# Nine rows of matmuls without a use are left out of the last cross attention stage of a decoder layer

**Profiler page.** The page is one execution under the profiler, slowest core; times in us unless marked ns, Lnnn a source line. Parts: engine busy times, 40 slices in busy tenths (PEclk is TensorE's granted clock), DMA queues, the critical chain, the costliest instruction groups (busy, mean ns, idle before and its releaser), DMA issues.

```text
span 430.8 us, 7968 instructions
## 1 busy us (share of the span) xinstructions
PE 379.1 (88%) x2708; PEld 275.2 (64%) x2709; DVE 240.7 (56%) x609; ACT 147.9 (34%) x179; POOL 153.2 (36%) x231
## 2 busy tenths in 40 slices
PE   6999869999989999899999889805899999999970
PEld 6755548666567656686656587804577777777760
DVE  3472337855467854577653477497225565555561
ACT  2335621445443345414445301070323323233220
POOL 2052211123241132341122650063405666666652
PEclk9899999999999999999999899955569999999995
DMA  8940000000050000120000490010101111110000
GB/s 261 375 170 2 2 31 20 1 2 2 2 195 0 0 0 0 49 97 0 0 0 0 135 344 17 2 49 12 50 2 30 50 45 42 41 56 27 23 20 0
DMA packets 19139, 23.18 MB, mean 54 GB/s; under 512 B 1912, under 2 KB 16022, under 8 KB 19120
## 3 DMA queue, kind: packets, MB, share of 16 engines
q1 hardware_dynamic: 14800, 16.61, 11.5%
q0 software_dynamic: 2208, 4.21, 3.2%
q10 hardware_dynamic: 2112, 2.11, 1.4%
HBM read 19.58 MB, written 5.12 MB: 57 GB/s over the span
## 4 chain that ended last, share of the span: by engine, by line
PE 62%; DVE 17%; issue 6%; ACT 6%; POOL 5%; DMA 2%; ACTq 0%; DVEq 0%; POOLq 0%
PE bank L631 10%; PE s_banks L702 8%; PE bank L717 8%; PE s_banks L951 7%; PE bank L974 7%; PE bank L772 4%; ACT at_space L486 4%; PE bank L962 3%; PE s_banks L747 2%; PE s_banks L956 2%; POOL at_space L349 2%; PE bank L616 2%; DMA tok<-x_rows,take 2%; POOL out L441 1%; DVE mx L1159 1%
## 5 line engine op out<-in xcount | busy, mean ns | idle before, releaser
L486 ACT ACTIVATE at_space<-s_banks 128x2048 f32<-128x2048 f32 x40 | 75.2, 1879 | 90.9 <-PE s_banks L702 90.9
L349 POOL TENSOR_SCALAR_AFFINE_SELECT at_space<-at_space 128x512 f32<-128x512 f32 (+1 forms) x56 | 38.4, 700 | 121.7 <-ACT at_space L486 121.7
L702 PE MATMUL s_banks<-qk_space 32*128 32x128 f32 (+3 forms) x512 | 45.8, 460 | 1.7 <-ACT at_space L486 1.2
L717 PE MATMUL bank<-at_space,batch_space 128*32 128x128 f32 (+3 forms) x512 | 39.5, 451 | 4.1 <-POOL at_space L349 3.8
L717 PEld LDWEIGHTS bank<-at_space,batch_space 128*32 128x32 f32 x512 | 15.4, 112 | 30.4 <-issue 18.2
L702 PEld LDWEIGHTS s_banks<-qk_space 32*128 32x128 f32 x512 | 22.4, 184 | 14.6 <-issue 5.9
L441 POOL DMA_INDIRECT out<-tok,put x23 | 24.0, 1042 | 18.9 <-POOL put L426 18.9
L1101 DVE COPY batch_space<-bank 128x512 f32<-128x512 f32 x16 | 11.1, 691 | 32.8 <-PE bank L717 32.8
L360 POOL TENSOR_TENSOR rstd<-ve,half 128x2 f32<-128x2 f32 x16 | 11.3, 707 | 46.7 <-DVE ve L1123 46.6
L550 ACT ACTIVATE tok<-s_banks 128x512 f32<-128x512 f32 x23 | 13.8, 600 | 38.9 <-PE s_banks L956 38.9
L616 PE MATMUL bank<-ident 128*128 128x128 f32 x170 | 25.2, 308 | 1.6 <-POOL ident L323 1.6
(11 more groups left out here) (209 smaller groups left out, 859.6 us busy)
## 6 DMA issues: line engine op xcount, KB each, us to landing
w_lo<-in_L_ffn_W SPq DMA_DIRECT2D x1, 4096.0 KB, 16.9
at_space<-in_L_ffn_W SPq DMA_DIRECT2D x1, 4096.0 KB, 15.7
x_rows<-xr ACTq DMA_DIRECT2D x4, 514.0 KB, 3.3
tok<-in_x SPq DMA_DIRECT2D x4, 512.0 KB, 4.5
tok<-in_ctx SPq DMA_DIRECT2D x4, 512.0 KB, 4.6
xr<-in_x SPq DMA_DIRECT2D x4, 512.0 KB, 3.5
out<-tok,put POOLq DMA_INDIRECT x23, 2.5
at_space<-in_L_attn_Wq SPq DMA_DIRECT2D x1, 256.0 KB, 2.9
```

Source lines behind the costliest of these rows:

```text
L349: ins = nc.gpsimd.affine_select(out=diag, in_=diag, compare_op=ALU.is_ge, fill=zero, base=0, pattern=[[0, diag.shape[1]], [1, P]], channel ...
L486: nc.scalar.activation(at[:, unit % 5 * STRIPS:(unit % 5 + 1) * STRIPS, :], s_space[:], ACT.Square, scale=float(F) ** -0.5).then_inc(s_tak ...
L702: last = nc.tensor.matmul(s_bank[a][:, col:col + L - j * P], k_all[rows, chunk, j * P:(j + 1) * P], q_of[parity][rows, chunk, j * P:L], st ...
L717: last = nc.tensor.matmul(av_bank[32 * a:32 * a + 32, j * P:L], v_ext[:, j, head_of(hg, a), :], at[:, unit * STRIPS + a, col:col + L - j * ...
```

**Timings so far.**

| what | before |
|---|---|
| time, median of 3 runs | 428.56 us (427.27 to 431.17) |
| the profiled execution's own time | 432.58 us |
| its span | 430.8 us |
| TensorE (PE) busy | 379.1 us, 88% |
| VectorE (DVE) busy | 240.7 us, 56% |
| ScalarE (ACT) busy | 147.9 us, 34% |
| GpSimd (POOL) busy | 153.2 us, 36% |
| fillers of L616, whole kernel | 25.2 us busy, 170 records |
| mean granted TensorE clock | 0.935 |

**Computes.**

```python
x = _layernorm(x + _L0_attn_ref(x, ...))        # causal, weights (q.k)**2, 16 heads
x = _layernorm(x + _L0_xattn_ref(x, ctx, ctx, ...))
x = _layernorm(x + _L0_ffn_ref(x, ...))         # top 1 of 8 experts, gelu, times the gate
# cross attention, per sequence:
score = jnp.einsum('bqd,bkd->bqk', Q, K) / jnp.sqrt(dk)   # keys from x, queries and mask causal
soft_score = jax.nn.softmax(score, axis=-1)
return jnp.einsum('bqk,bkd->bqd', soft_score, V)          # values from ctx
# router:
logits = x_red @ wg_n.T
```

**Modification.** All nine calls of `keep_clock` between the loop and the router are taken out, 60 matmuls by their arguments. The calls at the start of the kernel and ahead of the experts stay.

```diff
             sums_done = heads_T(ROUNDS, GROUPS - 1)
-            keep_clock(5)
             wait_emptied(sums_done)
             o_done = transposed(o_n)
-            keep_clock(4)
             wait_emptied(o_done)
             to_rows(w_o, yT)
-            keep_clock(12)
             half_done = keys(ROUNDS, 0)
-            keep_clock(4)
             cross_scores(half_done, [0, 1])
             last_key = keys(ROUNDS, 1)
-            keep_clock(4)
             exps = cross_scores(last_key, [2, 3])
             done = probs_T(exps, 0)
-            keep_clock(5)
             cross_out(0, done)
             done = probs_T(exps, 1)
-            keep_clock(8)
             cross_out(1, done)
             rows_T(ROUNDS, 0)
-            keep_clock(14)
             rows_done = rows_T(ROUNDS, 1)
-            keep_clock(4)
             logits(rows_done)
```

**Forecast.** No single engine was taken as the bound: TensorE and VectorE alternate on one chain. A clock loss of 6.3 us less 1 us saved gave 5.3 us more, 433.8 us, with a range from 427.5 to 440 us.

**Effect.** Slower: a run takes 1.9% more time than it did.

The kernel got slower. Without the nine rows it takes 437.53 us (median of 4 runs, 436.32 to 438.03); the kernel before took 428.89 us beside it (4 runs, 427.27 to 431.17), 8.6 us less. The ratio is 1.0193, with a 95% interval from 1.014 to 1.0246. Executions over 1.5% slower than the fastest of their kernel, as the traced one of the kernel before, are left out of the ratios in this document, so that these need not be the ratio of the two medians beside them. The profiled execution took 437.04 us, with a span of 435.3 us and a mean granted clock of 0.918 in place of 0.935.

A forecast was written before the change was run, and what follows sets the result against it.

The forecast's parts named there:

- the fillers mostly fill idle turns: Last cross attention stage: the 60 useless matmuls mostly fill TensorE's idle turns; four ahead of the scores lie on the chain, 0.89 us.
- leaving them out saves 1 us: Rows ending just ahead of a product in the stage: at most about 0.9 us saved for each, 1 us in all.
- the clock falls in the waits: Last cross attention stage: without fillers its waits are long enough that 1.2 GHz was expected over much of it.
- two thirds of the four largest products then run at half of it, 6.3 us: Products of 1.48, 3.29, 3.27 and 1.86 us: all at half clock cost 9.4 us more, two thirds counted, 6.3 us.
- a rise during the scores: Dense scores of the stage: the clock was to rise there, so only two thirds of the 9.4 us was counted.
- the four products are the whole price: Stage: only four products, together 9.90 us, were charged for the lower clock, 6.3 us, against 1 us saved.
- the wait behind it that the prediction looked at: After the output projection, until the transposes of x1: an otherwise idle wait, most of it covered by twelve fillers.
- each product stand in the chain at full length: Last cross attention stage: TensorE and VectorE take turns on one chain, with each TensorE product in it at full length.
- the experts do not change: Behind the stage: the router and the experts keep their own fillers and should not change.

**Why the prediction was right in its direction and too small in its size.**

The main cause of the slowdown is TensorE's clock in the last cross attention stage, from the last transposes of the heads to the router logits. Without the fillers it fell to 1.2 GHz inside the stage, in three stretches, and the stage took 43.1 us in place of 35.9. The products that ran there grew: the scores from 1.48 to 2.94 and from 3.29 to 5.02 us, the logits from 1.86 to 3.60; the large product with the values ran between two stretches, at full clock, and kept its 3.27 us. Putting the rows back in parts shows that the rows do it: with the third to fifth alone the scores went back to 1.58 and 3.27 us, with the last two alone the logits went back to 1.95 us, and with the first two alone the output projection went from 6.44 back to 3.72 us, which it also did in two traces without them.

Firmest are the first scores and the logits, which ran wholly or partly at half clock in all five traces that lacked the rows ahead of them and at full clock in all five that had them. The whole executions agree: the mean granted clock was 0.909 to 0.934 in all eight of the kernel after, and 0.935 to 0.957 in all of the kernel before for which it is on record. The Trainium skill, in "TensorE: Matmul & The Clock Gate" under "What's actually happening", puts it as "the default state is throttled, and activity releases the throttle". By that the fillers are activity, and these traces agree: with all rows the granted clock was 1.00 through the whole stage in three traces of three, and with none it fell to 0.50 in it in three of three.

The prediction was 433.8 us, 5.3 us more than before, with a range up to 440 us; measured were 437.53 us, 8.6 us more. Step by step:

- **That the fillers mostly fill idle turns, and that leaving them out saves 1 us.** The first half held, the saving was about zero. From the start of the first transposes of x1 to the first scores 1.45 us passed with the four fillers and 1.90 without them, and the 0.45 us between is about what the transposes grew by at half clock (0.66 to 1.13). The chain of waits had listed the fillers only because they ended last; VectorE's copy behind them, 0.70 us with 0.04 us at either end, took their place at once.
- **That the clock falls in the waits and that two thirds of the four largest products then run at half of it, 6.3 us.** The mechanism was right, and so was a rise during the scores, though it came late: the clock was back at 1.00 at about 265 us. Those four products grew by 1.46 + 1.73 + 0 + 1.74 = 4.9 us on the chain, 1.4 us less than the term.
- **That the four products are the whole price.** This term was too small. The clock also fell ahead of the output projection, sooner than in the wait behind it that the prediction looked at, so that the projection itself took 6.44 us in place of 3.72. Nor does each product stand in the chain at full length, as the prediction has it: with the fillers, 2.01 us of the projection did. So the growth cost 1.55 us on the chain: from the start of the projection to that of the first transposes of x1 9.21 us passed in place of 7.66. The transposes ahead of the scores and of the logits went from 0.66 to 1.13 us each. Together that is the 2.3 us by which the stage's 7.2 us exceed the four products.
- **That the experts do not change.** This stays open. The stage leaves 1.4 us of the 8.6 by the first pair of traces, and 2.5 by the means of three traces of each kernel (42.2 and 36.1 us). With more fillers ahead of the experts their first 16 us ran at 1.00 in both kernels, the experts took 120.1 and 119.9 us, and the kernels were 5.8 us apart, a ratio of 1.0144. Without them it was 1.0193 and 1.0167 in two comparisons, so 1 to 2 us of the outcome may lie in the start of the experts. That is within the noise: the interval of the second of these ratios alone goes from 1.0059 to 1.0274. The experts took 121.3 and 126.5 us in two traces of the kernel before, and 124.5 to 127.1 us in the six traces that missed rows and had the old fillers there, so it is not shown that the change makes their start slower.

That the predicted 5.3 us came within 2 us of the stage's 7.2 is partly luck: a term that was 1.4 us too large stood against a saving of 1 us that did not come and 2.3 us that were left out.

A first theory of the experiments fell as well: each stretch was to have a fixed price that its row saves. The gains of the stage with the first two, the third to fifth, and the last two rows put back were 3.8, 5.4 and 4.9 us, 14.1 where 7.2 were lost. With no row ahead of it the output projection ran wholly or partly at half clock in three traces and at full clock in two; the second scores at half in two of five; the first scores in five of five. Those two of five were the two in which the projection had been slow as well (6.44 and 6.53 us), so the stretches may hang together; why is open. Beside the trace with no row in which the projection ran at full clock (a stage of 40.3 us), the last two rows alone (38.2 us) gained 2.1 us, just what the logits and the transposes ahead of them shrank by. The two rows between the transposes of the probabilities and the product with the values, which looked idle in every trace up to then, cost 0.96% (0.47 to 1.46%) when they alone were left out, and in that trace the product behind them took 4.95 in place of 3.26 us. The Trainium skill, in "TensorE: Matmul & The Clock Gate" under "What's actually happening", says that the number of matmuls before the clock rises differs between runs of one kernel. In these traces the place of the change differed too: without rows ahead of it the projection took 6.44, 6.53, 5.41, 3.72 and 3.72 us. A single trace therefore tells neither all the waits that can lose the clock nor how often they do.

**What to carry to other kernels.**

In a chain where TensorE and another engine take turns, look at the granted clock under each product before the waits are left empty: a filler that fits into a wait can be free. Here the nine rows added nothing that the traces show (at full clock, 4.08 us passed from the first to the last transposes of the rows with fourteen fillers between them and 4.08 without) and were worth about 6 us in the stage. A filler that the chain of waits names may only be the last of two things that end together; look for what stands right behind it. And where a clock can fall at several places, compare stages over more than one trace, and hold the clock at the other places if the price of one is wanted.

**What the runs showed of the hardware that was not expected.**

- The clock did not need one long gap of TensorE to fall. In the kernel after it fell at about 244.5 us, during transposes of 1.27 us that had a wait of 1.02 us ahead of them and one of 0.78 us behind, while waits of 1.27 and 2.17 us around the products with the values left it at 1.00 in six of seven traces without rows there.
- A TensorE that the profile shows as busy throughout can stay at half clock: the first 16 us of the experts had 16.00 us busy at 0.50 in one execution of the kernel before, and in another execution of it the same work ran at a mean of 0.93.
- One kernel, unchanged, took from 425.5 to 434.8 us over its runs here. Two traces of it, of 432.58 and 426.0 us, differ by 5.2 us in the experts, whose first 16 us ran at 0.50 in the one and at 0.93 in the other.
